# A graph-attention stage: two of five count blocks per unit multiplied on GpSimd, VectorE's factors moved to PSUM

### What is the reference?

```python
h_att = features @ Watt_w + Watt_b
a1, a2 = a[:d], a[d:]
e = leaky_relu(h_att[src] @ a1 + h_att[dst] @ a2, 0.2)
e = e - max(e)
exp_e = exp(e)
denom = segment_sum(exp_e, dst)
alpha = exp_e / (denom[dst] + 1e-09)
h_msg = features @ W1_w + W1_b
h_neigh = segment_sum(h_msg[src] * alpha, dst)
sum_h, prod_h = features + h_neigh, features * h_neigh
x = layernorm(x + leaky_relu(sum_h + prod_h @ W2_w + W2_b, 0.2))
```

### Which lines change?

In units 0 to 19 VectorE multiplies three of the five blocks and GpSimd the last two (`by_dve`, `POOL_K`, `SHARED`). GpSimd multiplies by factors that ScalarE has made: max(g, s) = relu(g - s) + s, two activations of 128x630 for each block, into four slots (`larger_at`). The gates that VectorE reads lie in PSUM (`ps_d`) for chunks 0 to 3, with a second copy in SBUF for ScalarE; the two copies of a chunk are made once VectorE is done with the chunk before, and those of chunk 4 ahead of all, in SBUF. ScalarE scales the messages group by group between the units, and the score columns move from `ps_d` to `ps_v`. GpSimd waits for the load of a unit and for its factors, and for nothing of the masked maxima.

```diff
@@ -2115,6 +2115,7 @@
             s1_all = tmp("s1_all", [1, 1])
             gate_top = tmp("gate_top", [P, 1])
             s1_bias = tmp("s1_bias", [P, 1])
+            s1_less = tmp("s1_less", [P, NB])
             s2_bias = tmp("s2_bias", [P, 1])
             part_bias = tmp("part_bias", [P, 1])
             eps_part = tmp("eps_part", [P, 1])
@@ -2137,7 +2138,8 @@
             neigh = plot([P, CB, D])[0:Q]
             prod = plot([P, CQ])
             total = plot([P, CQ])
-            sloped = plot([P, CB, D])[0:Q]
+            slope_room = plot([P, CB * D])
+            sloped = slope_room[0:Q, :].rearrange("p (b d) -> p b d", d=D)
             steep = plot([P, CB, D])[0:Q]
             late_lo = tmp("late_lo", [P, 2, CB, LK + 1])
             late_one = mask_room[:, 0:8 * CB * (LK + 1) * P].bitcast(F32).rearrange("p (u t n) -> p u t n", u=2, n=P)
@@ -2173,12 +2175,13 @@
             gm = sem("gm")
             linked_done = sem("linked_done")
             hop = sem("hop")
-            parts_done = sem("parts_done")
             gates_done = sem("gates_done")
             msg_scaled = sem("msg_scaled")
             eps_made = sem("eps_made")
             c_here = sems("c_here", CR)
             w_done = sem("w_done")
+            w_pool = sem("w_pool")
+            larger_made = sem("larger_made")
             a_used = sem("a_used")
             raw_done = sem("raw_done")
             inv_done = sem("inv_done")
@@ -2202,6 +2205,27 @@
             MIX_LAST = max(MIX_AT)
             ACT_DIVIDES, ACT_FIRST, ACT_LAST = 3, 2, 2
             GM_S1, GM_MAX, GM_EPS = 3, 12, 16
+
+            SHARED = (NC - 1) * HB
+            POOL_K = 2
+            LARGER = 4
+
+            def by_dve(n):
+                return HG - POOL_K if n < SHARED else HG
+
+            def dve_before(n):
+                return sum(by_dve(u) for u in range(n))
+
+            def gates_at(c):
+                return ps_d_flat[:, 0:CQ] if c < NC - 1 else gates[:, c * CQ:(c + 1) * CQ]
+
+            def gates_count(c):
+                return (4 if c == 0 else 5) + min(c, NC - 2)
+
+            def larger_at(m):
+                if m % LARGER == 0:
+                    return slope_room[:, 0:CQ]
+                return gates[:, m % LARGER * CQ:(m % LARGER + 1) * CQ]
 
             def num(c, b, n):
                 return ps_wh[0:Q, c % 2, b // 3, b % 3 * MR:b % 3 * MR + n]
@@ -2283,6 +2307,14 @@
                 pool.wait_ge(xt_zero, 2)
                 for c in range(NC):
                     refined(pool, mv, c, stats_done, rough, refine, rstd_done, 0)
+                for n in range(SHARED):
+                    pool.wait_ge(c_here[n % CR], (n // CR + 1) * 16)
+                    for k in range(POOL_K):
+                        m = n * POOL_K + k
+                        pool.wait_ge(larger_made, (2 * n + 1) * POOL_K + k + 1)
+                        counts_here = c_in[:, n % CR, :, by_dve(n) + k, :]
+                        nc.gpsimd.tensor_tensor(counts_here, larger_at(m).rearrange("p (t n) -> p t n", n=Q), counts_here,
+                                                ALU.mult).then_inc(w_pool, 1)
                 for c in range(NC - 1):
                     refined(pool, mv2, c, stats_done, rough, refine, rstd_done, NC)
 
@@ -2359,7 +2391,7 @@
 
                 def score_columns():
                     for t in range(NB):
-                        mm = nc.tensor.matmul(ps_d[0:Q, 1, 256 + t:257 + t], x1_t[:, t * Q:(t + 1) * Q], wa2b[:, 0:1],
+                        mm = nc.tensor.matmul(ps_v[0:Q, 1, 256 + t:257 + t], x1_t[:, t * Q:(t + 1) * Q], wa2b[:, 0:1],
                                               start=True, stop=True)
                     mm.then_inc(hop, 1)
 
@@ -2429,7 +2461,10 @@
                     if h == 0 and c >= 2:
                         pe.wait_ge(raw_done, c - 1)
                     for k in range(HG):
-                        pe.wait_ge(w_done, n * HG + k + 1)
+                        if k < by_dve(n):
+                            pe.wait_ge(w_done, dve_before(n) + k + 1)
+                        else:
+                            pe.wait_ge(w_pool, n * POOL_K + k - by_dve(n) + 1)
                         for b in range(CB):
                             mm = nc.tensor.matmul(num(c, b, D + 1), c_in[:, n % CR, b, k, :], msg_sb[:, h * HG + k, 0:D + 1],
                                                   start=h == 0 and k == 0 and b % 3 == 0, stop=h == HB - 1 and k == HG - 1,
@@ -2453,8 +2488,28 @@
             @block.scalar
             def _(act):
                 def gate_chunk(c):
-                    nc.scalar.activation(gates[:, c * CQ:(c + 1) * CQ], s2_b[:, c * CQ:(c + 1) * CQ], ACT.Exp,
-                                         bias=s2_bias[:, 0:1], scale=SLOPE - 1.0).then_inc(gates_done, 1)
+                    if c < NC - 1:
+                        if c:
+                            act.wait_ge(w_done, dve_before(c * HB))
+                        nc.scalar.activation(gates[:, 0:CQ], s2_b[:, c * CQ:(c + 1) * CQ], ACT.Exp, bias=s2_bias[:, 0:1],
+                                             scale=SLOPE - 1.0)
+                    nc.scalar.activation(gates_at(c), s2_b[:, c * CQ:(c + 1) * CQ], ACT.Exp, bias=s2_bias[:, 0:1],
+                                         scale=SLOPE - 1.0).then_inc(gates_done, 1)
+
+                def larger(n):
+                    c, h = UNITS[n]
+                    act.wait_ge(gates_done, gates_count(c))
+                    for k in range(POOL_K):
+                        m, j = n * POOL_K + k, h * HG + by_dve(n) + k
+                        if m >= LARGER:
+                            act.wait_ge(w_pool, m - LARGER + 1)
+                        nc.scalar.activation(larger_at(m), gates[:, 0:CQ], ACT.Relu, bias=s1_less[:, j:j + 1],
+                                             scale=1.0).then_inc(larger_made, 1)
+                    for k in range(POOL_K):
+                        m, j = n * POOL_K + k, h * HG + by_dve(n) + k
+                        act.wait_ge(larger_made, 2 * n * POOL_K + k + 1)
+                        nc.scalar.activation(larger_at(m), larger_at(m), ACT.Identity, bias=s1_gate[:, j:j + 1],
+                                             scale=1.0).then_inc(larger_made, 1)
 
                 def keep(c):
                     act.wait_ge(a_used, (c + 1) * HB)
@@ -2471,6 +2526,8 @@
 
                 def slope(c):
                     act.wait_ge(y_mm, c + 1)
+                    if c == 0:
+                        act.wait_ge(w_pool, SHARED * POOL_K)
                     need(act, summed, 2 * c)
                     nc.scalar.activation(sloped[:, :, :], out_flat(c)[0:Q, 0:CB * P].rearrange("p (b d) -> p b d", d=D),
                                          ACT.Copy, scale=SLOPE).then_inc(slope_done, 1)
@@ -2539,22 +2596,30 @@
                 act.wait_ge(gm, GM_S1 + 5)
                 act.wait_ge(msg_done, NC)
                 nc.scalar.activation(s1_gate[:], msg_sb[:, :, MR - 1], ACT.Exp, bias=s1_bias[:, 0:1],
-                                     scale=1.0 - SLOPE).then_inc(parts_done, 1)
+                                     scale=1.0 - SLOPE).then_inc(gates_done, 1)
                 nc.scalar.activation(s1_part[:], msg_sb[:, :, MR - 1], ACT.Exp, bias=part_bias[:, 0:1],
-                                     scale=SLOPE).then_inc(parts_done, 1)
+                                     scale=SLOPE).then_inc(gates_done, 1)
+                act.wait_ge(gates_done, 1)
+                nc.scalar.activation(s1_less[:], s1_gate[:], ACT.Copy, scale=-1.0).then_inc(gates_done, 1)
                 gate_chunk(0)
-                act.wait_ge(parts_done, 2)
-                for b in range(NB):
-                    nc.scalar.activation(msg_sb[:, b, 0:D + 1], msg_sb[:, b, 0:D + 1], ACT.Copy,
-                                         scale=s1_part[:, b:b + 1]).then_inc(msg_scaled, 1)
-                for c in range(1, NC):
-                    gate_chunk(c)
-                for c in range(KEPT):
-                    keep(c)
-                act.wait_ge(hop, 3)
-                act.wait_ge(gm, GM_EPS)
-                nc.scalar.activation(eps_raw[:], ps_d[0:Q, 1, 256:256 + NB], ACT.Exp, bias=eps_bias[0:Q, 0:1],
-                                     scale=-1.0).then_inc(eps_made, 1)
+                gate_chunk(NC - 1)
+                act.wait_ge(gates_done, 2)
+                for n in range(SHARED):
+                    c, h = UNITS[n]
+                    if c and h == 0:
+                        gate_chunk(c)
+                    larger(n)
+                    if c == 0:
+                        for b in range(h * HG, (h + 1) * HG):
+                            nc.scalar.activation(msg_sb[:, b, 0:D + 1], msg_sb[:, b, 0:D + 1], ACT.Copy,
+                                                 scale=s1_part[:, b:b + 1]).then_inc(msg_scaled, 1)
+                    elif h == 1:
+                        keep(c - 1)
+                    if n == FROM:
```

(13 more changed lines are left out.)

### Where does the old version spend its time?

The page is one execution under the profiler, slowest core; times in us unless marked ns, Lnnn a source line. Parts: engine busy times, 40 slices in busy tenths (PEclk is TensorE's granted clock), DMA queues, the critical chain, the costliest instruction groups (busy, mean ns, idle before and its releaser), DMA issues. The chain is left out here.

```text
span 1384.5 us, 27852 instructions
## 1 busy us (share of the span) xinstructions
PE 1156.9 (84%) x8980; PEld 940.2 (68%) x9072; DVE 1199.6 (87%) x2226; ACT 856.2 (62%) x2125; POOL 813.5 (59%) x905
## 2 busy tenths in 40 slices
PE   5786776799989868899979999999999495877895
PEld 4453454457778646788757887777777484877895
DVE  8798876649999869899879999999998579999986
ACT  2564575577878878788878888888876054000023
POOL 3377777777777777777777777777777320000011
PEclk9697898799999999999999999999999797889998
DMA  8232242266998477899698998998898883766661
GB/s 258 80 92 83 82 131 81 75 160 173 241 271 235 150 249 219 236 245 253 207 238 222 271 261 256 241 260 231 241 268 226 210 254 116 237 207 231 226 218 38
DMA packets 246566, 276.09 MB, mean 199 GB/s; under 512 B 35079, under 2 KB 194470, under 8 KB 243078
## 3 DMA queue, kind: packets, MB, share of 16 engines
q1 hardware_dynamic: 197762, 183.84, 45.1%
q0 software_dynamic: 25792, 53.29, 12.2%
q10 hardware_dynamic: 22852, 37.02, 11.9%
HBM read 162.85 MB, written 111.20 MB: 198 GB/s over the span
## 5 line engine op out<-in xcount | busy, mean ns | idle before, releaser
L1977 POOL DMA_INDIRECT edge_rows<-x_rows,pos x806 | 779.6, 967 | 252.8 <-issue 229.5
L1475 ACT ACTIVATE h_edge<-ps_wh,w_col 128x128 f32<-128x128 f32 x808 | 229.3, 367 | 105.4 <-PE ps_wh L1276 100.3
L1320 PEld LDWEIGHTS ps_d<-back_one,back 128*128 128x128 f32 x1914 | 231.6, 193 | 60.9 <-issue 57.2
L1320 PE MATMUL ps_d<-back_one,back 128*128 128x128 f32 x1914 | 240.7, 278 | 5.1 <-DVE agg_t L1794 4.6
L1283 PE MATMUL ps_wh<-wf,filt 128*128 128x128 f32 x1616 | 236.6, 292 | 0.8 <-DVE filt L1577 0.7
L1269 PE MATMUL ps_v<-f_t,wf 128*128 128x512 f32 x400 | 222.4, 639 | 0.0
L1581 DVE TENSOR_TENSOR x_rows<-ps_wh,h_edge 128x512 f32<-128x512 f32 x202 | 138.2, 684 | 89.8 <-DMA edge_rows<-x_rows,pos 50.1
L1283 PEld LDWEIGHTS ps_wh<-wf,filt 128*128 128x128 f32 x1616 | 207.3, 201 | 2.8 <-DVE filt L1577 2.8
L1112 PE MATMUL ps_wh<-yard 128*128 128x150 bf16 x1575 | 138.4, 233 | 59.8 <-DVE yard L1102 37.4
L2434 PE MATMUL ps_wh<-loan,yard 128*126 128x129 f32 x1250 | 155.9, 289 | 37.8 <-DVE yard L2692 29.9
L1112 PEld LDWEIGHTS ps_wh<-yard 128*128 128x128 bf16 x1575 | 109.0, 100 | 105.0 <-DVE yard L1102 81.2
(11 more groups left out here) (344 smaller groups left out, 1368.2 us busy)
## 6 DMA issues: line engine op xcount, KB each, us to landing
c_tab<-yard SPq DMA_DIRECT2D x25, 1575.0 KB
yard<-c_tab SPq DMA_DIRECT2D x25, 1575.0 KB, 6.6
dst_bc<-dst ACTq DMA_DIRECT2D x99, 252.0 KB
back<-edge_rows SPq DMA_DIRECT2D x42, 516.0 KB
edge_rows<-x_rows,pos POOLq DMA_INDIRECT x806
back<-edge_rows SPq DMA_DIRECT2D x48, 258.0 KB
m_tab<-yard SPq DMA_DIRECT2D x25, 393.8 KB
mask_room<-m_tab SPq DMA_DIRECT2D x5, 1968.8 KB, 12.7
```

The lines of the kernel that those rows point to most:

```text
L1320: mm = nc.tensor.matmul(acc(c), back_rows(n)[:, k0 + t, 0:D], back_one[:, m % 2, o + t, :], start=t == 0, stop=t == k1 - k0 - 1, skip_grou ...
L1475: copy = nc.scalar.activation(h_edge[:, j, q, :], ps_wh[:, bank, 1, q * D:(q + 1) * D], ACT.Copy, scale=w_col[:, t(q)])
L1977: return pool.indirect_dma_start(table[s], bass.IndirectOffsetOnAxis(places_here, 0), rows, None)
```

### How long did it take before?

| what | before |
|---|---|
| time, median of 3 runs | 1388.13 us (1387.0 to 1388.74) |
| profiled execution, its own time | 1386.31 us |
| profiled execution, span | 1384.5 us |
| mean granted TensorE clock | 0.928 |
| busy in the whole span: PE, DVE, ACT, POOL | 1156.9, 1199.6, 856.2, 813.5 us |
| first and last of the 125 products of VectorE start at | 1162.3 and 1361.1 us |
| VectorE busy from 1180 to 1300 us | 120.0 us |
| TensorE busy from 1180 to 1300 us | 93.37 us (granted clock 0.79 to 1.00) |
| TensorE busy from 1300 to 1360 us | 60.0 us (granted clock 1.00) |
| DMA share from 1180 to 1300 us, per 20 us | 0.48 to 0.83 |

### What was predicted before the run?

VectorE bounds the stage up to unit 15, then TensorE. Of a 23.6 us ceiling exclusion leaves 17; further collisions and 1 to 2 us for gate copies leave 12 to 13 us gained: 1375 us, between 1362 and 1392.

### What happened to the run time?

Faster: a run takes 0.79% less time than it did.

| what | before | after |
|---|---|---|
| time, median | 1387.57 us (1385.21 to 1388.74, 4 runs) | 1376.13 us (1374.69 to 1377.21, 4 runs) |
| ratio to before, 95% interval | | 0.9921 [0.9908, 0.9935] |
| span of the profiled execution | 1384.5 us | 1375.2 us |
| first product of unit 0 starts at | 1162.32 us | 1163.86 us |
| first product of unit 15 starts at | 1298.52 us | 1288.86 us |

The kernel became 11.4 us faster. So the stretches in the last two rows say more than the span: 11.2 us were won between unit 0 and unit 15 and none behind it.

A forecast was written before the change was run, and what follows sets the result against it.

The forecast's parts named there:

- The ceiling of 23.6 us: Units 0 to 14, bounded by VectorE: two of five products fewer save 1.57 us a unit, 15 x 1.57 = 23.6 us at most.
- nothing from unit 15 on: Units 15 to 19: TensorE bounds them at 5.7 us a unit, so relieving VectorE gives nothing back.
- GpSimd and ScalarE can carry their share: Per unit, GpSimd's two products need about 2.8 us and ScalarE's four activations 3.2 us; both fit in 5.7 us.
- Maxima and GpSimd's products exclude each other: Units 0 to 14, if the operand port excludes them: 9.5 us with two maxima, 6.2 with one; 17 us left.
- The size of the loss: Units 0 to 14: exclusion leaves 17 of 23.6 us; further collisions and added gate copies leave about 12 to 13 us.
- added copies of the gates: At the start: the additional gate copies cost 1 to 2 us.
- further collisions: Where maxima and GpSimd products collide: some further loss, given no size of its own.
- The way to the other side: Units 0 to 14: GpSimd products hold VectorE up 2.8 us a unit against 1.57 saved; 18 us slower, 1406 us; slower 0.20.

### Why was the prediction right?

The prediction was 1375 us, between 1362 and 1392. The change made the kernel 11.4 us faster (1387.57 to 1376.13 us). The stage works through 25 units of five 128x630 products each; in the first 15 units VectorE also takes masked maxima over 128x3150 (`agg_t<-mask_room,loan`), two a unit at first and one from unit 8 on. The main cause: VectorE, which bounds the stage up to unit 15, was relieved of 30 products worth 23.6 us there, and lost 12.4 us again because its masked maxima and GpSimd's products, each with two operands in SBUF, exclude each other. The maxima grew from 85.3 to 97.7 us; 23.6 - 12.4 = 11.2 us is what the stretch from unit 0 to unit 15 became shorter (136.20 to 125.00 us).

- **The ceiling of 23.6 us (1.57 us for two products, in each of 15 units), and nothing from unit 15 on.** Right. With GpSimd's products left out the kernel took 1364.41 us, 23.5 us less than before. In units 15 to 19 VectorE was relieved as well, but TensorE bounds them: from the first product of unit 15 to the end it is 86.0 us before and 86.3 us after.
- **GpSimd and ScalarE can carry their share, 2.8 and 3.2 us a unit.** Right. GpSimd's two products take 2.8 or 3.0 us when nothing holds them, ScalarE's four activations 0.81 us each. In none of the runs did the trace show TensorE waiting for GpSimd between 1155 and 1300 us.
- **Maxima and GpSimd's products exclude each other; VectorE's products out of PSUM do not.** This was put as an "if", and it is shown from both sides. With VectorE's gates moved back to SBUF the kernel took 1409.11 us, and VectorE's products a mean of 1244 ns in place of 863. With the maxima's second operand a repeated constant in PSUM it took 1364.59 us and a maximum 3434 ns, as before the change. The Trainium skill, page "SBUF — State Buffer", section "SBUF: two separate sides", has it so: the pair of ports that VectorE and GpSimd share is an exclusive lock, held for a whole instruction, and a VectorE operation with two SBUF inputs takes part in it against a GpSimd operation that reads SBUF. By this rule, the traces agree: a maximum takes up to 4.75 us beside a product of 1.3 us (3.43 us alone), and such a product up to 4.73 us.
- **The size of the loss.** The prediction gave exclusion 0.5 us a unit (23.6 down to 17 us), and took off 1 to 2 us for the added copies of the gates; the 2 to 4 us that its 12 to 13 us of gain leave for further collisions were not worked out from anything. The mechanism and the total came out right, the terms did not: that their sum lies within 2 us of the time is in part luck. Exclusion took 12.4 us, 0.83 us a unit: the prediction let all of VectorE's 2.35 us of products hide GpSimd's, while in truth GpSimd takes its turn at each end of a maximum, between two of them as well. Units with two maxima won 0.3 us each (1.1 expected, 1.6 with GpSimd's products left out), units with one 1.24 us each (1.1 expected, 1.6 with GpSimd's products left out). The copies of the gates cost nothing: ScalarE makes them under the second early maximum, and VectorE's unit 0 starts at the end of that maximum before and after.
- **The way to the other side** was that each GpSimd product falls among the maxima and holds VectorE up in full, 1406 us. Not here: 12.4 us over the 15 units is 30% of the 15 x 2.8 = 42 us that this would be. But the kernel was one operand away from it: with the gates in SBUF, VectorE's products collide too, and the time was 1409 us.
- **Does it matter where GpSimd's products fall?** Little in sum. When GpSimd waited for the maxima of a unit, its products began with VectorE's and only the first maximum of a unit grew, by 0.50 or 0.75 us. That won 3.9 us in the eight units with two maxima and lost 1.9 us in the seven with one. The maxima took 95.7 us in place of 97.7, and the time was 1374.44 us, ratio 0.9912 [0.9885, 0.9939] to before: not told apart from the changed kernel. GpSimd's two products last longer (2.8 or 3.0 us) than VectorE's three (2.35 us).

The profile after has a second, small loss. Behind the three products of unit 15 VectorE runs four operations on 25 columns, in the timeline before and then after the change:

```profile
1302.45 0.17 DVE L2699 TENSOR_SCALAR none_low<-best 128x25 f32<-128x25 f32 x1
1302.53 0.26 DVE L2700 SCALAR_TENSOR_TENSOR raised<-best,low_less,loan 128x25 f32<-128x25 f32 x1
1302.83 0.19 DVE L2702 TENSOR_TENSOR cand<-raised,none_low 128x25 f32<-128x25 f32 x1
1303.05 0.18 DVE L2703 TENSOR_REDUCE cand_max<-cand 128x1 f32<-128x25 f32 x1
```
```profile
1291.21 1.15 DVE L2761 TENSOR_SCALAR none_low<-best 128x25 f32<-128x25 f32 x1
1292.28 1.59 DVE L2762 SCALAR_TENSOR_TENSOR raised<-best,low_less,loan 128x25 f32<-128x25 f32 x1
1293.90 1.21 DVE L2764 TENSOR_TENSOR cand<-raised,none_low 128x25 f32<-128x25 f32 x1
1295.15 0.18 DVE L2765 TENSOR_REDUCE cand_max<-cand 128x1 f32<-128x25 f32 x1
```

Three of the four wait for a GpSimd product each, 3.3 us in all. The chain of waits runs through them, but little of it reaches the end, since TensorE is busy with unit 15 meanwhile: it starts unit 16 at 1296.29 us, after waiting 0.38 us for VectorE. With GpSimd's products left out the four take 0.17 to 0.26 us again, and from the first product of unit 15 to the end it is 86.1 us in place of 86.3.

### What carries over to other kernels?

Work given from VectorE to GpSimd is worth its time only as far as VectorE does not read two SBUF operands meanwhile; count every such operation beside it, the ones that the change does not touch as well, and put one operand of each in PSUM if there is room. Moving only some of them makes the gain partial (here 11.4 of 23.5 us), moving none makes a loss (21 us). No run shows the whole gain in a kernel that keeps its maxima: the one that reached it with GpSimd's products in place (1364.59 us) read a constant in PSUM where the 3150 scores would have to lie. And in a loop of unequal operations expect the waiting engine to step in at each end of an instruction, not where there would be room for it.

### What did the runs show of the hardware?

- GpSimd's 128x630 f32 product of two SBUF operands ran in 1.30 to 1.53 us, VectorE's in 0.87 us. In the kernel whose maxima read PSUM the second product of every even unit took about 1.30 us, every other about 1.53. Its factors and its counts both lie elsewhere than those of the others; no run shows which of the two makes the difference. Alternating with a 3.43 us maximum, both engines got one instruction each in turn; neither was shut out over several. The 0.08 us read-out between two maxima is not needed for it: with VectorE's gates in SBUF, three of its products with nothing between them took 6.0 us beside GpSimd's.
- A VectorE operation of 25 columns (0.17 to 0.26 us alone) took 0.9 to 1.6 us beside GpSimd's products. One of the three delayed, `none_low`, has a single tensor input, from SBUF; the reduction behind them, also of one SBUF input, stayed at 0.18 us. No run here separates the two. The Trainium skill, page "SBUF — State Buffer", section "SBUF: two separate sides", also counts operations in a 2-port mode among those that take the lock; the trace of `none_low` agrees with this, but does not show whether it ran in that mode.
- Reading the second operand of the masked maximum from PSUM in place of SBUF did not change its time: 3434 ns both ways.
